# Experts' second product without the bias rows on PE; VectorE adds the bias at the copy

## Chip, cores and metric

One core of a Trainium2 chip runs the whole program. The metric is device time in microseconds; the kernel before takes 516.13 us (median of three runs, 515.54 to 520.06).

## What is computed

The program is one transformer block on 8 images of 192 channels and 16 x 16 positions: a delta-rule mixer, then a layer of eight experts over the 2048 tokens, of which each token uses two. Only the experts matter here:

```python
h = jax.nn.gelu(xf @ w_fc[j].T + b_fc[j], approximate=True)
y = h @ w_proj[j].T + b_proj[j]
out = out + comb[:, j:j + 1] * y
```

`xf` has 192 columns, `h` 768, `y` 192. The change is about `+ b_proj[j]`.

## The kernel before

The program has four stages, each a block in which the five engines run their own instruction lists and wait for each other by semaphores: the mixer's chunks, the scan, the routing, and the experts. The first two are not touched.

In the routing stage (line 1186 on) every token's two experts are found, and (token, expert) pairs are sorted into 23 slots of 256 rows, all rows of a slot belonging to one expert. `owner[0, s]` is the expert of slot s. SyncE meanwhile writes things to memory and loads them back in another layout: the tokens (`d_x`), the bias of the first product as two rows of float16, a high and a low part (`w_up[4]`), and the bias of the second product in the same way (`bpw`, two rows of 8 x 192).

In the expert stage (line 1428 on) each slot s goes through these steps:

- GpSimd gathers the slot's rows from memory (L1557). PE turns them in six transposes (`transposes`, L1440), VectorE copies them to `xs` (L1522), and ScalarE makes the rows that carry the first bias (L1498).
- PE's first product, `up`: for each of the six blocks of 128 hidden columns five matmuls over 256 rows (30 in all, L1454). ScalarE applies gelu to pairs of blocks (three, L1509), into `hw`. VectorE splits each pair into a float16 high part `hh` (L1532) and a low part `hl` (L1534), three of each per slot.
- PE's second product, `down`: a slot's 256 rows are two halves of 128, which are two column ranges of PSUM bank 6. First one matmul puts the bias into both halves (L1465: two rows of `ones` against the two rows of `bpw`, 384 columns). Then, block by block, three products (hh with the high weights, hl with the high weights, hh with the low weights) for each of the two halves: 36 matmuls of 192 columns (L1473). Before the first block of pair i it waits for `hl` of that pair (L1469).
- VectorE copies bank 6 to `yo` (L1541) and GpSimd scatters `yo` to memory in two indirect DMAs (L1570).

The order on PE is written out: `up(s + 1)`, `transposes(s + 2)`, `down(s)`. PE looks up the expert of the next slot with `value_load` (L1479), from which it works out the addresses of the weights. The order on VectorE is: the three splits of slot s, `rows_in(s + 2)`, the wait for `down(s)`, the copy to `yo`, then the splits of slot s + 1. VectorE works strictly in this order. In the last slots there is nothing left to prefetch: `down(21)` and `down(22)` follow `up(22)` directly.

After the last scatter the results are loaded per token, weighted and added by VectorE (L1548), and stored.

Of the kernel before, what the change touches and what calls it, by code (L numbers as in the profile page):

```python
# [18 lines left out]
B, C, L = 8, 192, 256  # L19
TP = 128  # L20
# [6 lines left out]
E, HID = 8, 768  # L27
# [25 lines left out]
def program(nc, x, consts, wqkvb, wo, gate, wfc, bias, wproj, out):  # L53
# [4 lines left out]
    with ctx:  # L58
# [16 lines left out]
        def dram(name, shape, dt=f32):  # L75
            return nc.dram_tensor(name, shape, dt, kind="Internal").ap()
# [6 lines left out]
        d_q = dram("d_q", (NT, TP, C))  # L83

        d_x = dram("d_x", (TP, NT, 2 * C), f16)
        d_b = dram("d_b", (2, E * (HID + C)), f16)
        d_y = dram("d_y", ((2 * NT + 6) * TP, C))


# [554 lines left out]
        CK, CT, CP = 0, 1, 2  # L644
        take = sb("take", [128, ST], u32)
        give = sb("give", [128, ST], u32)
        bpw = sb("bpw", [2, E, C], f16)
        ones = sb("ones", [128, TP], f16)
        ident16 = sb("ident16", [128, TP], f16)
        xb = [sb(f"xb{u}", [66, WIDE], f16) for u in range(2)]  # L650
# [28 lines left out]
        with ExitStack() as scan:  # L679
# [41 lines left out]
            with nc.Block() as block:  # L721
# [281 lines left out]
                def _(pe):  # L1003
# [141 lines left out]
                    turn_o(NC - 1, 1, NC // 2 - 1)  # L1145
                    project(NC - 1, 1, NC // 2 - 1)

        route = ctx.enter_context(ExitStack())

        def sbr(name, shape, dt=f32):  # L1150
# [35 lines left out]
        with nc.Block() as block:  # L1186

            @block.sync
            def _(sp):

                for k, part in enumerate((bqh, bql)):
                    sp.dma_start(d_b[k:k + 1, 0:E * HID].rearrange("a (q n) -> (a q) n", q=64), part[:, 0:E * HID // 64])\
                        .then_inc(s_bp, 16)
                    sp.dma_start(d_b[k:k + 1, E * HID:E * (HID + C)].rearrange("a (q n) -> (a q) n", q=64),
                                 part[:, E * HID // 64:E * (HID + C) // 64]).then_inc(s_bp, 16)
                with sp.Fori(0, B // 2) as r:
                    for u in range(4):
                        by_constant(sp, r + 1)
                        sp.wait_ge(r16_done[u], ONE + r + 1)
                        sp.dma_start(d_x[:, ds(4 * r + u, 1), :].rearrange("p t c -> p (t c)"), x16[u][:, :])\  # L1200
                            .then_inc(st_x[u], 16)
                sp.wait_ge(s_bp, ONE + 64)
                sp.dma_start(w_up[4][64:66, :, :].rearrange("p e n -> p (e n)"), d_b[:, 0:E * HID]).then_inc(s_bp, 16)
                sp.dma_start(bpw[:, :, :].rearrange("p e n -> p (e n)"), d_b[:, E * HID:E * (HID + C)]).then_inc(s_bp, 16)
                sp.wait_ge(s_bp, ONE + 96)
                for u in range(4):
                    sp.wait_ge(st_x[u], ONE + 16 * (B // 2))

# [219 lines left out]
        with nc.Block() as block:  # L1428

            @block.tensor  # L1430
            def _(pe):
                def transposes(s):
                    b = s % RB
                    pe.wait_ge(rw_ld[b], 32 * (s // RB + 1))
                    if s:
                        pe.wait_ge(xs_in, ONE + s)
                    for half in range(2):
                        for k in range(3):
                            at = k * WIDE + half * TP
                            last = nc.tensor.transpose(turned[:, at:at + TP], row[b][:, half, k * TP:(k + 1) * TP],  # L1440
                                                       ident16[:, :])
                    last.then_inc(xs_t, 1)

                def up(s, e):
                    u = s % 2
                    pe.wait_ge(xs_in, ONE + s + 1)
                    pe.wait_ge(xb_in, ONE + s + 1)
                    if s >= 2:
                        pe.wait_ge(hw_done, ONE + NP * (s - 1))
                    w = [t[0:66 if k == 4 else 128, ds(e, 1), :].rearrange("p e n -> p (e n)") for k, t in enumerate(w_up)]  # L1450
                    for m in range(HB):
                        for k in range(5):
                            x = xb[u][:, :] if k == 4 else xs[u][:, (k % 3) * WIDE:(k % 3 + 1) * WIDE]
                            last = nc.tensor.matmul(ps[:, NP * u + m // 2, (m % 2) * WIDE:(m % 2 + 1) * WIDE],  # L1454
                                                    w[k][:, m * 128:(m + 1) * 128], x, start=(k == 0), stop=(k == 4))
                        if m % 2:
                            last.then_inc(fc_done, 1)

                def down(s, e):
                    u = s % 2  # L1460
                    ph, pl, bias = (t[:, ds(e, 1), :].rearrange("p e n -> p (e n)") for t in (pjh, pjl, bpw))
                    y = [ps[:, 6, half * C:(half + 1) * C] for half in range(2)]
                    if s:
                        pe.wait_ge(yo_done, ONE + s)
                    nc.tensor.matmul(ps[:, 6, 0:2 * C], ones[0:2, :], bias.unsqueeze(1).broadcast_to([2, 2, C]),  # L1465
                                     start=True, stop=False, skip_group_check=True)
                    for m in range(HB):
                        if m % 2 == 0:
                            pe.wait_ge(hl_done, ONE + NP * s + m // 2 + 1)  # L1469
                        for k, (hs, ws) in enumerate(((hh, ph), (hl, ph), (hh, pl))):  # L1470
                            for half in range(2):
                                at = (m % 2) * WIDE + half * TP
                                last = nc.tensor.matmul(y[half], hs[u][:, m // 2, at:at + TP],  # L1473
                                                        ws[:, m * C:(m + 1) * C], start=False,
                                                        stop=(m == HB - 1 and k == 2), skip_group_check=True)
                    last.then_inc(dn_done, 1)

                def expert(s):
                    return pe.value_load(owner[0:1, s:s + 1], min_val=0, max_val=E - 1)  # L1479

                transposes(0)
                transposes(1)
                now = expert(0)
                up(0, now)
                for s in range(SL):
                    if s + 1 < SL:
                        after = expert(s + 1)
                        up(s + 1, after)
                    if s + 2 < SL:
                        transposes(s + 2)  # L1490
                    down(s, now)
                    now = after
# [23 lines left out]
            @block.vector  # L1516
            def _(dve):
                def rows_in(s):
                    dve.wait_ge(xs_t, ONE + s + 1)
                    if s >= 2:  # L1520
                        dve.wait_ge(fc_done, ONE + NP * (s - 1))
                    nc.vector.tensor_copy(xs[s % 2][:, :], turned[:, 0:3 * WIDE]).then_inc(xs_in, 1)  # L1522

                rows_in(0)
                rows_in(1)
                for s in range(SL):
                    u = s % 2
                    for i in range(NP):
                        dve.wait_ge(hw_done, ONE + NP * s + i + 1)
                        if s >= 2:  # L1530
                            dve.wait_ge(dn_done, ONE + s - 1)
                        nc.vector.tensor_copy(hh[u][:, i, :], hw[u][:, i, :]).then_inc(hh_done, 1)  # L1532
                        dve.wait_ge(hh_done, ONE + NP * s + i + 1)
                        nc.vector.tensor_tensor(hl[u][:, i, :], hw[u][:, i, :], hh[u][:, i, :], ALU.subtract)\  # L1534
                            .then_inc(hl_done, 1)
                    if s + 2 < SL:
                        rows_in(s + 2)
                    dve.wait_ge(dn_done, ONE + s + 1)
                    if s >= YB:
                        dve.wait_ge(s_ysc[s % YB], 32 * (s // YB))  # L1540
                    nc.vector.tensor_copy(yo[s % YB][:, :, :],  # L1541
                                          ps[:, 6, 0:2 * C].rearrange("p (a n) -> p a n", a=2)).then_inc(yo_done, 1)
                for i in range(NT // PT):
                    dve.wait_ge(ya_ld[i], ONE + 16)
                    for k, g in enumerate((g1, g2)):
                        dve.wait_ge(s_add, ONE + 2 * i + k)  # L1546
                        for t in range(i * PT, (i + 1) * PT):
                            last = nc.vector.scalar_tensor_tensor(r_sb[:, t, :], ya[t // HT][:, t % HT, k, :], g[:, t:t + 1],  # L1548
                                                                  r_sb[:, t, :], ALU.mult, ALU.add)
                        last.then_inc(s_add, 1)  # L1550
# [100 lines left out]
```

## Time and profile before

| | us |
|---|---|
| median of three runs | 516.13 |
| lowest, highest | 515.54, 520.06 |
| the profiled execution | 517.57 |
| its span, from the first to the last instruction | 515.8 |

The profiled execution's own time is 1.8 us over its span (work around the span) and 1.4 us over the median. Busy shares of the span: PE 73%, VectorE 59%, GpSimd 47%, ScalarE 38%. The expert stage fills about 315 to 500 us. A profile line names an instruction by its line in the kernel, its engine and operation, and what it writes and reads; the chain that ended last is followed back from the last instruction, each piece to what released it. Times in the timeline are us from the start of the span.

### The profile page before, as it was taken

How to read it: one execution, taken by the hardware profiler on the slowest of the kernel's cores; microseconds unless marked ns; L12 is line 12 of the kernel's file. 1: busy time of each engine (PE TensorE's matmuls, PEld its weight loads, DVE VectorE, ACT ScalarE, POOL GpSimd, SP SyncE). 2: the span in 40 equal slices, each digit the busy share in tenths (PEclk: the TensorE clock that was granted, in tenths of full speed). 3: DMA queues.
4: the chain of work that ended last, by engine and by line, in shares of the span. 5: the costliest groups of instructions: out<-in, count | busy, mean ns of one | idle time of the engine just before them, and what ended most of it. 6: DMA issues, size and time to landing. Idle time of an engine off the chain costs nothing. (4 is left out here: it accounts for less than half of the span.)

```text
span 515.8 us, 20237 instructions
## 1 busy us (share of the span) xinstructions
PE 376.1 (73%) x8195; PEld 309.1 (60%) x8195; DVE 302.0 (59%) x626; ACT 196.2 (38%) x436; POOL 242.1 (47%) x328
## 2 busy tenths in 40 slices
PE   0578989753369787999963521899999999999800
PEld 0355656542257576877753421699998899999700
DVE  2646576683124473677765884356667666666517
ACT  4456565541224453777763501222222222222100
POOL 1432214983499943455634403445565555553310
PEclk9968786776555775999985555699999999999965
DMA  5012236027892174777641301211211112321163
GB/s 199 0 47 96 92 131 180 26 96 198 196 290 81 50 170 161 227 240 229 193 140 35 94 0 24 54 39 57 62 60 58 58 55 55 63 58 37 34 231 151
DMA packets 38786, 54.98 MB, mean 107 GB/s; under 512 B 13190, under 2 KB 33190, under 8 KB 38600
## 3 DMA queue, kind: packets, MB, share of 16 engines
q1 hardware_dynamic: 30826, 29.42, 18.7%
q0 software_dynamic: 7616, 23.21, 15.8%
q10 hardware_dynamic: 288, 1.57, 0.7%
q8 instruction: 39, 0.64, 0.5%
q14 instruction: 17, 0.14, 0.1%
HBM read 35.47 MB, written 18.71 MB: 105 GB/s over the span
## 5 line engine op out<-in xcount | busy, mean ns | idle before, releaser
L1570 POOL DMA_INDIRECT d_y<-yo,give x46 | 46.5, 1010 | 70.7 <-DVE yo L1541 63.7
L1454 PE MATMUL ps<-xs,w_up 128*128 128x256 f16 x552 | 79.3, 277 | 0.3 <-issue 0.3
L1557 POOL DMA_INDIRECT row<-d_x,take x46 | 45.5, 989 | 38.3 <-POOLq L1186 24.6
L1454 PEld LDWEIGHTS ps<-xs,w_up 128*128 x552 | 54.3, 99 | 7.9 <-issue 0.5
L1498 ACT ACTIVATE xb<-xs 64x256 f16<-64x256 f16 x23 | 9.6, 417 | 114.1 <-DVE xs L1522 114.1
L1534 DVE TENSOR_TENSOR hl<-hw,hh 128x512 f16<-128x512 f32 x69 | 50.5, 732 | 2.3
L772 POOL TENSOR_SCALAR kx<-kvt,cst 128x192 f32<-128x192 f32 x32 | 30.8, 969 | 37.3 <-DMA kvt<-d_kv 29.6
L1473 PE MATMUL ps<-pjh,hh 128*128 x276 | 45.5, 247 | 0.8 <-DVE hl L1534 0.7
L1473 PE MATMUL ps<-pjh,hl 128*128 x276 | 45.3, 246 | 0.0
L1473 PE MATMUL ps<-pjl,hh 128*128 x276 | 45.3, 246 | 0.0
L1541 DVE COPY yo<-ps 128x384 f32<-128x384 f32 x23 | 12.8, 558 | 54.5 <-PE ps L1473 54.5
L1509 ACT ACTIVATE hw<-ps 128x512 f32<-128x512 f32 x69 | 35.9, 580 | 6.8 <-PE ps L1454 6.8
L1454 PE MATMUL ps<-xb,w_up 66*128 66x256 f16 x138 | 38.4, 279 | 0.0
L1532 DVE CAST hh<-hw 128x512 f16<-128x512 f32 x69 | 34.1, 494 | 3.8 <-ACT hw L1509 3.8
L576 PE MATMUL ps<-wqh,tTh 96*128 96x384 f16 (+1 forms) x64 | 26.0, 406 | 9.4 <-DVE tTl L478 7.6
L1026 PE MATMUL ps<-kvt,mb 32*32 32x32 f32 x1536 | 20.3, 214 | 12.4 <-issue 7.5
L311 POOL TENSOR_TENSOR r_sb<-x_sb,tw 128x384 f32<-128x384 f32 (+1 forms) x8 | 7.9, 993 | 43.4 <-DVE tw L467 43.4
L616 PE MATMUL ps<-kqT 16*32 16x64 f32 x1536 | 19.9, 231 | 10.9 <-DVE gm L513 9.2
L1026 PEld LDWEIGHTS ps<-kvt,mb 32*32 32x32 f32 x1536 | 18.3, 126 | 14.9 <-issue 14.3
L484 DVE TENSOR_REDUCE ssw<-sqw 128x48 f32<-128x768 f32 x8 | 7.6, 953 | 32.2 <-POOL sqw L321 32.2
L1473 PEld LDWEIGHTS ps<-pjh,hh 128*128 128x128 f16 x276 | 23.2, 98 | 5.3 <-issue 5.3
L576 PE MATMUL ps<-wqh,tTl 96*128 96x384 f16 (+1 forms) x64 | 26.1, 408 | 0.0
(222 smaller groups left out, 942.9 us busy)
## 6 DMA issues: line engine op xcount, KB each, us to landing
pjs<-wproj POOLq DMA_DIRECT2D x8, 576.0 KB, 7.2
d_kv<-kvw SPq DMA_DIRECT2D x8, 384.0 KB, 2.5
d_pt<-ptw SPq DMA_DIRECT2D x16, 192.0 KB
kvt<-d_kv SPq DMA_DIRECT2D x16, 192.0 KB, 3.5
pt<-d_pt SPq DMA_DIRECT2D x16, 192.0 KB, 3.1
x_sb<-wfc POOLq DMA_DIRECT2D x8, 384.0 KB, 5.4
fcs<-wfc POOLq DMA_DIRECT2D x8, 384.0 KB, 5.4
d_q<-qw SPq DMA_DIRECT2D x8, 192.0 KB, 2.7
```

Source lines behind the costliest of these rows:

```text
L576: last = nc.tensor.matmul(ps[:, bank, 0:width], ts[u][:, j, hf, :], ws[:, hf, first:first + width], start=(k == 0), stop=(k == 5))
L616: last = nc.tensor.matmul(ps[cols, 4 + q, 64 * a:64 * a + 64], kqT[j][rows, a, 0, cols], kqT[j][rows, a, :, cols], start=True, stop=True)
L772: last = nc.gpsimd.tensor_scalar(dst[:, :, a, :].rearrange("p g (h d) -> p g h d", d=D), src.rearrange("p (g h) d -> p g h d", g=HG), cst[ ...
L1026: last = nc.tensor.matmul(ps[rows, 4, 32 * h:32 * h + 32], mb[u][rows, h, :, :].rearrange("p c i -> p (c i)"), kvt[u][rows, h, :], start=T ...
L1454: last = nc.tensor.matmul(ps[:, NP * u + m // 2, (m % 2) * WIDE:(m % 2 + 1) * WIDE], w[k][:, m * 128:(m + 1) * 128], x, start=(k == 0), st ...
L1473: last = nc.tensor.matmul(y[half], hs[u][:, m // 2, at:at + TP], ws[:, m * C:(m + 1) * C], start=False, stop=(m == HB - 1 and k == 2), ski ...
L1509: nc.scalar.activation(hw[u][:, i, :], ps[:, NP * u + i, :], ACT.Gelu_apprx_tanh, scale=1.0 / WSCALE).then_inc(hw_done, 1)
L1532: nc.vector.tensor_copy(hh[u][:, i, :], hw[u][:, i, :]).then_inc(hh_done, 1)
L1534: nc.vector.tensor_tensor(hl[u][:, i, :], hw[u][:, i, :], hh[u][:, i, :], ALU.subtract)\
L1541: nc.vector.tensor_copy(yo[s % YB][:, :, :], ps[:, 6, 0:2 * C].rearrange("p (a n) -> p a n", a=2)).then_inc(yo_done, 1)
L1557: nc.gpsimd.indirect_dma_start(row[s % RB][:, half, :], None, d_x.rearrange("p t c -> (p t) c"), bass.IndirectOffsetOnAxis(ap=take[:, at:a ...
L1570: nc.gpsimd.indirect_dma_start(d_y, bass.IndirectOffsetOnAxis(ap=give[:, at:at + 1], axis=0), yo[s % YB][:, half, :], None).then_inc(s_ysc ...
```

## The change

The bias matmul of `down` goes, and with it the tile `bpw` and its trip through memory. The second bias goes to memory as float32 (`d_p`) and is loaded for all experts on all 128 partitions (`bp_all`, 128 x 1536 float32, 768 KB). In `down`, one half's 18 matmuls run to the end before those of the other half begin; the waits for `hl` are met while the first half runs, and each half's first matmul starts its accumulation. VectorE looks up the slot's expert with a `value_load` of its own after the wait for `down(s)`, and the copy from bank 6 becomes an addition of `bp_all[:, e]` to both halves.

```diff
-        d_b = dram("d_b", (2, E * (HID + C)), f16)
+        d_b = dram("d_b", (2, E * HID), f16)
+        d_p = dram("d_p", (1, E * C))
...
-        bpw = sb("bpw", [2, E, C], f16)
...
+        bp_all = sb("bp_all", [128, E, C])
         route = ctx.enter_context(ExitStack())
...
+                sp.dma_start(d_p.rearrange("a (q n) -> (a q) n", q=64), bq[:, E * HID // 64:E * (HID + C) // 64])\
+                    .then_inc(s_bp, 16)
                 for k, part in enumerate((bqh, bql)):
                     sp.dma_start(d_b[k:k + 1, 0:E * HID].rearrange("a (q n) -> (a q) n", q=64), part[:, 0:E * HID // 64])\
                         .then_inc(s_bp, 16)
-                    sp.dma_start(d_b[k:k + 1, E * HID:E * (HID + C)].rearrange("a (q n) -> (a q) n", q=64),
-                                 part[:, E * HID // 64:E * (HID + C) // 64]).then_inc(s_bp, 16)
...
-                sp.wait_ge(s_bp, ONE + 64)
+                sp.wait_ge(s_bp, ONE + 48)
                 sp.dma_start(w_up[4][64:66, :, :].rearrange("p e n -> p (e n)"), d_b[:, 0:E * HID]).then_inc(s_bp, 16)
-                sp.dma_start(bpw[:, :, :].rearrange("p e n -> p (e n)"), d_b[:, E * HID:E * (HID + C)]).then_inc(s_bp, 16)
-                sp.wait_ge(s_bp, ONE + 96)
+                sp.dma_start(bp_all[:, :, :].rearrange("p e n -> p (e n)"),
+                             d_p[0:1, :].broadcast_to([128, E * C])).then_inc(s_bp, 16)
+                sp.wait_ge(s_bp, ONE + 80)
...
                 def down(s, e):
                     u = s % 2
-                    ph, pl, bias = (t[:, ds(e, 1), :].rearrange("p e n -> p (e n)") for t in (pjh, pjl, bpw))
-                    y = [ps[:, 6, half * C:(half + 1) * C] for half in range(2)]
+                    ph, pl = (t[:, ds(e, 1), :].rearrange("p e n -> p (e n)") for t in (pjh, pjl))
                     if s:
                         pe.wait_ge(yo_done, ONE + s)
-                    nc.tensor.matmul(ps[:, 6, 0:2 * C], ones[0:2, :], bias.unsqueeze(1).broadcast_to([2, 2, C]),
-                                     start=True, stop=False, skip_group_check=True)
-                    for m in range(HB):
-                        if m % 2 == 0:
-                            pe.wait_ge(hl_done, ONE + NP * s + m // 2 + 1)
-                        for k, (hs, ws) in enumerate(((hh, ph), (hl, ph), (hh, pl))):
-                            for half in range(2):
+                    for half in range(2):
+                        for m in range(HB):
+                            if half == 0 and m % 2 == 0:
+                                pe.wait_ge(hl_done, ONE + NP * s + m // 2 + 1)
+                            for k, (hs, ws) in enumerate(((hh, ph), (hl, ph), (hh, pl))):
                                 at = (m % 2) * WIDE + half * TP
-                                last = nc.tensor.matmul(y[half], hs[u][:, m // 2, at:at + TP],
-                                                        ws[:, m * C:(m + 1) * C], start=False,
+                                last = nc.tensor.matmul(ps[:, 6, half * C:(half + 1) * C], hs[u][:, m // 2, at:at + TP],
+                                                        ws[:, m * C:(m + 1) * C], start=(m == 0 and k == 0),
                                                         stop=(m == HB - 1 and k == 2), skip_group_check=True)
                     last.then_inc(dn_done, 1)
...
                     dve.wait_ge(dn_done, ONE + s + 1)
                     if s >= YB:
                         dve.wait_ge(s_ysc[s % YB], 32 * (s // YB))
-                    nc.vector.tensor_copy(yo[s % YB][:, :, :],
-                                          ps[:, 6, 0:2 * C].rearrange("p (a n) -> p a n", a=2)).then_inc(yo_done, 1)
+                    e = dve.value_load(owner[0:1, s:s + 1], min_val=0, max_val=E - 1)
+                    nc.vector.tensor_tensor(yo[s % YB][:, :, :], ps[:, 6, 0:2 * C].rearrange("p (a n) -> p a n", a=2),
+                                            bp_all[:, ds(e, 1), :].broadcast_to([128, 2, C]), ALU.add).then_inc(yo_done, 1)
```

## Rows read from the trace of the kernel before

**Rows 1.** Page: the chain that ended last, shares of the span by line

```profile
PE ps L1454 15%; PE ps L1473 13%; DVE r_sb L1548 2%; PE ps L1440 2%; DMA x_sb<-d_y 1%; PE ps L1465 1%; DMA row<-d_x,take 1%; POOL row L1557 1%; DMA d_y<-yo,give 0%; POOL d_y L1570 0%; POOLq L1428 0%; DVE yo L1541 0%; DVEq L1428 0%; DVEq L1546 0%; SPq L1422 0%
```

**Rows 2.** Chain in order of time (start, length, what): one slot, the end

```profile
404.52 0.34 PE ps L1440 x6
404.86 0.26 PE ps L1465
405.12 3.08 PE ps L1473 x36
408.20 3.30 PE ps L1454 x30
411.50 0.34 PE ps L1440 x6
...
484.62 0.57 DVE yo L1541
```

**Rows 3.** Waits, 315 to 500 us: total, times, longest

```profile
DVE yo L1541 <- PE ps L1473: 54.5, 23, 2.8
...
PE ps L1473 <- DVE hl L1534: 0.7, 1, 0.7
```

**Rows 4.** Timeline of one slot (start, length, what, how many)

```profile
404.36 0.50 PE L1440 MATMUL ps<-ident,row 128*128 128x128 f16 x6
404.79 0.33 PE L1465 MATMUL ps<-bpw,ones 2*128 x1
405.06 0.34 PE L1473 MATMUL ps<-pjh,hh 128*128 x2
...
407.87 0.33 PE L1473 MATMUL ps<-pjl,hh 128*128 x2
...
408.24 0.56 DVE L1541 COPY yo<-ps 128x384 f32<-128x384 f32 x1 [2.43 <-PE ps L1473]
...
411.62 0.77 DVE L1534 TENSOR_TENSOR hl<-hw,hh 128x512 f16<-128x512 f32 x1
```

**Rows 5.** Timeline of the last two slots

```profile
477.99 0.56 DVE L1541 COPY yo<-ps 128x384 f32<-128x384 f32 x1 [2.69 <-PE ps L1473]
...
481.11 0.69 DVE L1534 TENSOR_TENSOR hl<-hw,hh 128x512 f16<-128x512 f32 x1
...
484.62 0.56 DVE L1541 COPY yo<-ps 128x384 f32<-128x384 f32 x1 [2.82 <-PE ps L1473]
...
487.95 0.69 DVE L1534 TENSOR_TENSOR hl<-hw,hh 128x512 f16<-128x512 f32 x1
...
488.79 0.34 PE L1473 MATMUL ps<-pjh,hh 128*128 x2
...
489.99 0.56 DVE L1541 COPY yo<-ps 128x384 f32<-128x384 f32 x1 [1.34 <-PE ps L1473]
```

**Rows 6.** Lines 1479, 1449, 1540, 1454: queue instructions (ns min/median/max, first and last start)

```profile
L1479 PEldq TENSOR_LOAD <-owner x23: 297/302/489, 324.6 to 476.4; - x23
L1479 PEldq FUSED_REGOPS  x23: 151/151/171, 325.1 to 476.8; - x23
L1479 PEldq SEQ_ASSERT  x23: 18/18/32, 325.4 to 477.0; - x23
...
L1449 PEldq EVENT_SEMAPHORE  x21: 51/51/51, 337.6 to 477.1; - x21
...
L1540 DVEq EVENT_SEMAPHORE  x20: 21/21/21, 356.1 to 488.0; - x20
...
L1454 PEldq FUSED_REGOPS  x138: 46/46/52, 325.6 to 480.3; - x138
```

**Rows 7.** Groups by shape (busy us, mean ns, idle before): one two-operand form reading PSUM

```profile
L510 DVE TENSOR_TENSOR ptw<-ps,cst 128x384 f32<-128x384 f32 x16 | 8.8, 551 | 3.5 <-PE ps L616 2.7 <-DVE beta L486 0.8
```

**Rows 8.** Waits of SyncE's queue in the routing stage

```profile
SPq L1186 <- PEq L1186: 20.2, 1, 20.2
```

**Rows 9.** DMA issues: KB each, us from issue to landing

```profile
ya<-d_y SPq DMA_DIRECT2D x1, 768.0 KB, 9.8
```

## The prediction

> **What bounds the kernel now.** I read the chain by line first. PE's lines carry it through the expert stage: the first product 15% of the span, the second 13%, the transposes 2%, the bias matmul 1% [rows 1]. The chain in order of time then shows why: from 335 to 481 us the same four pieces follow each other without a gap, transposes 0.34, bias 0.26, second product 3.08, first product 3.30, so 6.98 us from one slot to the next (404.52 to 411.50) [rows 2]. The waits agree. VectorE waits 23 times for PE, 54.5 us in all, and PE waits only once for VectorE's low part, 0.7 us [rows 3]; that is in the last slot. So PE sets the pace, and VectorE has some 2.4 us to spare in each slot. The question is how much of this spare time the change eats.
>
> For that VectorE's loop has to be read from the timeline. It copies bank 6 at 408.24, then makes three splits, and the third low part ends at 411.62 + 0.77 = 412.39, that is 4.15 us after the copy began [rows 4]. In the kernel before, the third pair is wanted by the 25th of the 36 matmuls, so nobody waits for it. At the end it is seen bare: low part done at 487.95 + 0.69 = 488.64, the 25th matmul at 488.79 (0.15 later), and the next copy 1.20 later at 489.99 [rows 5]. These 1.20 us are the last 12 matmuls and their drain.
>
> **PE's part.** With the bias matmul gone, the second product follows the transposes. Six transposes at 0.34 / 6 = 0.057 that begin at 404.36 would let it begin at 404.70; it begins at 405.06 [rows 2, 4]. So 0.36 us per slot go, more than the 0.16 that 384 columns take at the rate below, since gaps stand on both sides of the two-row matmul. From below, 0.16 is what the columns alone give back; I take 0.36, because waits at other places of the same queue leave no gap. PE alone would then need 6.62 us per slot. Running one half's 18 matmuls in a row costs nothing: 36 take 3.08 in turns, or 0.083 for 192 columns in steady state (405.06 to 407.87 is 17 pairs), and the first product already adds five in a row to the same columns at 3.30 / 30 = 0.110 for 256, the same rate per column [rows 2, 4].
>
> But the order moves a wait. One half touches all three pairs in its 18 matmuls, so the third pair is wanted by the 13th matmul instead of the 25th, with 24 matmuls still behind it. From the end of the third low part to the next copy there are now 0.15 + 1.20 + 12 x 0.083 = 2.34 us instead of 1.35 [rows 4, 5].
>
> **VectorE's part.** The addition in place of the copy costs nothing: a two-operand form from PSUM at the same 128 x 384 takes 0.551 on average, the copy 0.56 [rows 4, 7]. The lookup does cost. It stands behind the wait for the second product, and VectorE's queue goes in order, so its whole length lies between the end of `down(s)` and the addition; queued behind it are the splits of slot s + 1, on which PE waits. VectorE has no such lookup now, PE has 23. There the load takes 0.302, the check's arithmetic 0.151, the check 0.018, and an address 0.046. With the steps between them, the last one begins at 476.4 and the next instruction at 477.1, so 0.7; with an address and its step some 0.1 more [rows 6]. On PE it is hidden by matmuls that are already queued; on VectorE nothing is queued. From below: the four durations without steps, 0.52. From above: the first lookup on PE, 324.6 to the first address at 325.6, and 0.1 for that address, 1.1 [rows 6]. I take 0.80, the warm one, since 22 of 23 are warm there. Call it v.
>
> **The sum.** VectorE's loop from copy to copy becomes 4.15 + 2.34 + v = 6.49 + v. With v = 0.80 that is 7.29, over PE's 6.62, and over the 6.98 of before. So PE now waits inside the first half, some 0.7 us per slot. In detail, each against before:
>
> - Slot 0 comes before the loop closes: -0.36, and its addition is v late: +0.44.
> - Slots 1 to 20: 20 x (7.29 - 6.98) = +6.2.
> - Slot 21 has no transposes and less traffic: third low part at 481.11 + 0.69 = 481.80, 3.81 after its copy at 477.99; 3.81 + 2.34 + 0.80 = 6.95 against 484.62 - 477.99 = 6.63: +0.32 [rows 5].
> - Slot 22 is bound by VectorE already: 4.02 + 2.34 + 0.80 = 7.16 against 489.99 - 484.62 = 5.37: +1.79 [rows 5].
>
> Together +8.8 us (that is 23 v - 9.65). All of it moves the last scatter and what follows. The profiled execution took 517.57; it would take 526.3. The median of the runs is 1.4 lower at 516.13, so I predict 524.9.
>
> **Edits at nothing.** SyncE writes one small block less and loads 768 KB more. A load of that size lands in 9.8 us at the longest [rows 9], and SyncE idles 20.2 us at the end of this stage, waiting for PE's list to end [rows 8]. Without that cover it would cost up to 9.8.
>
> **Two rules of the Trainium skill.** A load into a queue's register took 0.302 us at the median here [rows 6]. The Trainium skill, DMA: Bandwidth & Descriptors, Latency and other measured facts, gives some 600 ns as its floor. The trace says half; by the page v would be 1.1, and the sum +15.7. The wait instruction lasts 21 ns on VectorE and 51 on PE [rows 6], so VectorE's queue looks no slower than PE's. The Trainium skill, Advanced Engine Details and Errata, Clock Domains, has VectorE's sequencer at 0.96 GHz and PE's at 1.2. By it v would be 0.80 x 1.25 = 1.0, an estimate from that page, and the sum +13.4; this rule speaks against the change, and stands among the rivals as a slower lookup.
>
> **Rivals.**
>
> - *The lookup is hidden* (faster). If it ran before the wait for `down(s)` ends, while VectorE idles its 2.4 us [rows 3, 4], v would be near 0; then VectorE's 6.49 lies under PE's 6.62, and 22 slots win 0.36 each, less 0.99 in slot 22 for the moved wait: -6.9, so 509.2. It decides from v = 0.42 down. For it: the queue reaches this place early. Against it: it is written behind the wait, and the other queue instructions stand in the order of the program. 0.10.
> - *The lookup costs as little as its bare parts*, v from 0.2 to 0.64, by which VectorE's loop ends within 0.3 us of the old 6.98. At 0.52: +2.3, 518.4. For it: the 21 ns of VectorE's wait instruction [rows 6]. 0.25.
> - *A slower lookup*, v from 0.95 to 1.1 or more: at 1.0 +13.4, 529.5; at 1.1 +15.7, 531.8. For it: the first, cold one on PE [rows 6]. 0.20.
> - *The wait goes to PE's queue*: the second half could work out its addresses again, which would load PE's queue and not VectorE. 12 address instructions more per slot at 0.046 and a step of some 0.08 (0.7 less the three durations, over three) are 1.5 us of queue time; it would end near the forecast too, with PE's gaps between the two products and not within the second. I count it with the forecast.
>
> **How the numbers follow.** My forecast, v between 0.64 and 0.95 and so 521 to 528, gets 0.45; the rivals 0.10, 0.25 and 0.20. 1% is 5.2 us, about what a measurement of this kernel can tell from no change. That makes 0.10 faster, 0.25 same, 0.65 slower. The range leaves out the hidden lookup and a few in a hundred at each end: 516.5 (v = 0.44) to 532 (v = 1.1).
>
> **What would show it.** Right: on PE a wait for `hl` (VectorE) in nearly every slot, of some 0.7 us, before the 13th matmul of the second product; the transposes followed at once by the second product; a period of 7.2 to 7.4; on VectorE a load, arithmetic and a check between the end of the second product and the addition, and an addition of 0.55. Wrong: if PE runs on without a gap at 6.6 per slot, the lookup is hidden; if the gap stands in front of the first product, it is PE's queue; if the routing stage ends later than its 315 us, the load of 768 KB is not hidden.

## The result and the profile after

The changed kernel takes 523.45 us (median of ten runs, 522.48 to 526.46); the kernel before, run beside it on the same chip, 518.25 (ten runs, 515.54 to 520.94). The ratio is 1.011, interval 1.0078 to 1.0141: slower by about 1%, as forecast in sign. The forecast was 524.9, in a range of 516.5 to 532.

| | before | after |
|---|---|---|
| profiled execution | 517.57 | 523.07 |
| its span | 515.8 | 521.0 |
| first gather to first copy to `yo` | 21.75 | 22.06 |
| mean period from copy to copy, slots 1 to 20 | 6.975 | 7.092 |
| slot 21 | 6.64 | 6.91 |
| slot 22 | 5.36 | 8.15 |
| expert stage, first gather (L1557) to last copy (L1541) | 173.25 | 178.96 |
| from the last copy to the end | 25.81 | 25.84 |

I compare the expert stage in itself, from its first gather to its last copy, because its beginning differs between executions of any kernel: the first gather started between 314.4 and 320.2 us in the executions shown below. The periods are taken from starts in nanoseconds, so a last digit can differ from that of two rounded lines. The stage grew by 5.7 us, and everything after it kept its length.

The chain that ended last by engine, in the kernel before:

```profile
PE 31%; DMA 2%; DVE 2%; issue 1%; POOL 1%; POOLq 0%; DVEq 0%; SPq 0%
```

The page of the changed kernel, busy times and the same chain:

```profile
PE 372.1 (71%) x8172; PEld 304.5 (58%) x8172; DVE 298.0 (57%) x626; ACT 196.1 (38%) x436; POOL 247.7 (48%) x328
...
DVE 12%; PE 11%; issue 9%; DVEq 3%; DMA 2%; POOL 1%; POOLq 0%; SPq 0%
```

PE lost 4 us of work (376.1 before) and the kernel became longer. In the chain of before PE had 31% and VectorE 2%; now VectorE has 12% and PE 11%, and VectorE's queue (DVEq, the lookup) stands in it with 3%.

The waits of the expert stage, 315 to 510 us (engine and line, what it waited for, total, times, longest):

```profile
DVE yo L1541 <- PE ps L1472: 59.4, 22, 4.1
...
PE ps L1472 <- DVE hl L1533: 8.7, 16, 2.6
```

PE waited once for VectorE's low part before, 0.7 us [rows 3]; now the profile lists 16 such waits, 8.7 us. The timeline of one slot shows where:

```profile
401.71 0.56 DVE L1541 TENSOR_TENSOR yo<-ps,bp_all 128x384 f32<-128x384 f32 x1 [2.62 <-PE ps L1472]
...
404.08 0.50 PE L1442 MATMUL ps<-ident,row 128*128 128x128 f16 x6
...
404.41 0.25 PE L1472 MATMUL ps<-pjh,hh 128*128 x1
...
404.87 0.69 DVE L1533 TENSOR_TENSOR hl<-hw,hh 128x512 f16<-128x512 f32 x1
...
405.32 0.25 PE L1472 MATMUL ps<-pjl,hh 128*128 x1
405.70 0.26 PE L1472 MATMUL ps<-pjh,hh 128*128 x1
...
407.68 0.25 PE L1472 MATMUL ps<-pjl,hh 128*128 x1
...
408.69 0.56 DVE L1541 TENSOR_TENSOR yo<-ps,bp_all 128x384 f32<-128x384 f32 x1 [2.67 <-PE ps L1472]
```

The second product follows the transposes at 404.41, 0.33 after they begin, where the bias matmul had made it 0.70 [rows 4]. The first twelve matmuls run at 0.083, the twelfth at 405.32. The 13th needs the third pair, whose low part ends at 404.87 + 0.69 = 405.56, and starts at 405.70, 0.30 late. This lateness stands in every slot from 1 to 21, between 0.30 and 0.61. The profile counts a wait only from the modelled end of the matmul before, so it lists no wait in seven of these slots, this one among them. In the slot after the next one it does:

```profile
419.21 0.25 PE L1472 MATMUL ps<-pjl,hh 128*128 x1
...
419.89 0.26 PE L1472 MATMUL ps<-pjh,hh 128*128 x1 [0.43 <-DVE hl L1533]
```

Back in the slot at 404: after the last matmul's start at 407.68 the addition starts at 408.69, 1.01 later; the copy came 0.29 after that matmul's start (408.24 less the last start at about 407.95) [rows 4]. The difference, 0.72, is the lookup. Its pieces on VectorE's queue (ns, shortest, median and longest):

```profile
L1540 DVEq TENSOR_LOAD <-owner x23: 300/303/558, 337.2 to 494.4; - x23
L1540 DVEq FUSED_REGOPS  x23: 190/190/206, 337.8 to 494.8; - x23
L1540 DVEq SEQ_ASSERT  x23: 23/23/35, 338.1 to 495.0; - x23
...
L1541 DVEq FUSED_REGOPS  x23: 57/57/65, 338.2 to 495.1; - x23
L1541 DVE TENSOR_TENSOR yo<-ps,bp_all x23: 557/558/559, 338.3 to 495.2; 128x384 f32<-128x384 f32 x23
```

The addition takes 558 ns, as long as the copy that it replaces.

### The profile page after: what moved, and what is told of

It is laid out like the page before. It is cut to its first block and busy times, and to the rows that moved or that the text cites. A ratio compares the mean times of both kernels' runs of the same rounds, so it can differ in the third digit from the quotient of the medians.

```text
span 521.0 us, 20281 instructions
## 1 busy us (share of the span) xinstructions
PE 372.1 (71%) x8172; PEld 304.5 (58%) x8172; DVE 298.0 (57%) x626; ACT 196.1 (38%) x436; POOL 247.7 (48%) x328
## 5 line engine op out<-in xcount | busy, mean ns | idle before, releaser
L1570 POOL DMA_INDIRECT d_y<-yo,give x46 | 50.1, 1089 | 72.3 <-DVE yo L1541 65.3
L1472 PE MATMUL ps<-pjh,hh 128*128 x276 | 69.0, 250 | 9.7 <-DVE hl L1533 8.7
L1472 PE MATMUL ps<-pjh,hl 128*128 x276 | 68.8, 249 | 0.0
L1472 PE MATMUL ps<-pjl,hh 128*128 x276 | 68.7, 249 | 0.0
L1557 POOL DMA_INDIRECT row<-d_x,take x46 | 46.0, 999 | 38.4 <-POOLq L1187 24.7
L1533 DVE TENSOR_TENSOR hl<-hw,hh 128x512 f16<-128x512 f32 x69 | 49.3, 715 | 2.4
L1541 DVE TENSOR_TENSOR yo<-ps,bp_all 128x384 f32<-128x384 f32 x23 | 12.8, 558 | 62.9 <-PE ps L1472 59.4
L1472 PEld LDWEIGHTS ps<-pjh,hh 128*128 128x128 f16 x276 | 27.2, 99 | 16.7 <-issue 15.2
L1472 PEld LDWEIGHTS ps<-pjl,hh 128*128 128x128 f16 x276 | 27.4, 99 | 0.3
L1472 PEld LDWEIGHTS ps<-pjh,hl 128*128 128x128 f16 x276 | 27.3, 99 | 0.0
L617 PEld LDWEIGHTS ps<-kqT 16*32 16x32 f32 x1536 | 17.0, 109 | 16.7 <-issue 16.3
```

The source lines that it names most:

```text
L617: last = nc.tensor.matmul(ps[cols, 4 + q, 64 * a:64 * a + 64], kqT[j][rows, a, 0, cols], kqT[j][rows, a, :, cols], start=True, stop=True)
L1472: last = nc.tensor.matmul(ps[:, 6, half * C:(half + 1) * C], hs[u][:, m // 2, at:at + TP], ws[:, m * C:(m + 1) * C], start=(m == 0 and k = ...
L1541: nc.vector.tensor_tensor(yo[s % YB][:, :, :], ps[:, 6, 0:2 * C].rearrange("p (a n) -> p a n", a=2), bp_all[:, ds(e, 1), :].broadcast_to([ ...
L1557: nc.gpsimd.indirect_dma_start(row[s % RB][:, half, :], None, d_x.rearrange("p t c -> (p t) c"), bass.IndirectOffsetOnAxis(ap=take[:, at:a ...
L1570: nc.gpsimd.indirect_dma_start(d_y, bass.IndirectOffsetOnAxis(ap=give[:, at:at + 1], axis=0), yo[s % YB][:, half, :], None).then_inc(s_ysc ...
```

## The experiments

Two theories stood against each other. **The loop**: VectorE's loop (splits, 13th matmul, the rest of the second product, lookup, addition) has outgrown PE's 6.61 us, and needs both the order of the halves and the lookup for that; either one alone fits under PE. **PE's order**: running one half behind the other, or its address instructions, costs PE itself. After the result a third question came up, why the steady period is 7.09 where the sum gave 7.29, and a fourth, why the last slot is 8.15 where it gave 7.16. Stage and periods below are read as in the table above, from each run's profiled execution.

### The lookup ahead of the wait

```diff
+                    e = dve.value_load(owner[0:1, s:s + 1], min_val=0, max_val=E - 1)
                     dve.wait_ge(dn_done, ONE + s + 1)
...
-                    e = dve.value_load(owner[0:1, s:s + 1], min_val=0, max_val=E - 1)
```

> The changed kernel with VectorE's lookup moved ahead of the wait for the second product; the order of the halves stays. Theory (the lookup of 0.72 us and the moved wait close VectorE's loop only together): loop 3.85 to 4.15 + 2.34 + 0.1 for the address = 6.3 to 6.6, under PE's 6.62, so a period of 6.6 in slots 1 to 21 (22 x -0.36) and +1 to +2 us in the last slot: 6 us faster than the kernel before (511 to 513 beside 518), PE with no wait for hl in the middle slots. Rival (the order of the halves by itself slows PE, the lookup is innocent): stays 4 to 6 us slower than the kernel before.

514.25 us against 519.11 of the kernel before beside it, ratio 0.9906 (0.9871 to 0.9941). The period is 6.62, PE's own, and the stage 166.36, 12.6 less than in the changed kernel. PE waits for the low part a single time, in the last slot (the waits of this run):

```profile
DVE yo L1541 <- PE ps L1472: 49.7, 23, 3.2
...
PE ps L1472 <- DVE hl L1533: 2.0, 1, 2.0
```

One line moved past a wait turns a loss of 1% into a gain of 1%, with the order of the halves left as it is. So neither the order nor PE's addresses cost anything in the steady slots; the place of the lookup decides.

### The halves in turns, the lookup left where it is

```diff
-                    for half in range(2):
-                        for m in range(HB):
-                            if half == 0 and m % 2 == 0:
-                                pe.wait_ge(hl_done, ONE + NP * s + m // 2 + 1)
-                            for k, (hs, ws) in enumerate(((hh, ph), (hl, ph), (hh, pl))):
+                    for m in range(HB):
+                        if m % 2 == 0:
+                            pe.wait_ge(hl_done, ONE + NP * s + m // 2 + 1)
+                        for k, (hs, ws) in enumerate(((hh, ph), (hl, ph), (hh, pl))):
+                            for half in range(2):
```

> The changed kernel with the two halves taking turns again as in the kernel before (no bias matmul, lookup behind the wait). Theory: loop 4.15 + 1.35 + 0.72 = 6.2, under PE's 6.62: period 6.6, the lookup costs 0.7 at the first and 0.7 at the last slot: 6 us faster than the kernel before. Rival (the lookup alone makes it slower): stays 4 to 6 us slower.

Here and in the next run each half still starts its own accumulation, and the second half's start falls between the first half's products; the work of every engine is unchanged. (The Trainium skill, PSUM — Partial Sum Buffer, The four PSUM rules, says that a starting matmul clears the accumulate bits over its whole bank, not over its own columns; by that the first half loses what its first matmul had put there. The profiles hold times and no sums, so they do not show whose share is missing.)

513.96 us, ratio 0.9904 (0.9867 to 0.9941); period 6.609. With the third pair wanted by the 25th matmul again the lookup lies in VectorE's spare time: its loop is 3.85 + 1.35 + 0.72 = 5.92, and it would be 6.22 with splits of 4.15. Undoing either part ends the loss.

### Both

The two edits above together.

> The changed kernel with both: halves in turns, lookup ahead of the wait. Theory: PE alone sets the pace, period 6.62, no price in the last slot: 23 x -0.36 = -8 us (510 beside 518), the fastest of all. If the bias matmul gives back only its 384 columns (0.16 us), period 6.8 and -4 us.

512.47 us, ratio 0.9877 (0.9839 to 0.9915); period 6.605, last slot 5.48, stage 165.24. In the steady slots it gains nothing on either edit alone, since each of them had already left PE as the bound. It gains in the last slot (5.48 against 7.03 and 7.43), where there is no first product to hide anything.

### The order alone, in the kernel before

```diff
-                    for m in range(HB):
-                        if m % 2 == 0:
-                            pe.wait_ge(hl_done, ONE + NP * s + m // 2 + 1)
-                        for k, (hs, ws) in enumerate(((hh, ph), (hl, ph), (hh, pl))):
-                            for half in range(2):
+                    for half in range(2):
+                        for m in range(HB):
+                            if half == 0 and m % 2 == 0:
+                                pe.wait_ge(hl_done, ONE + NP * s + m // 2 + 1)
+                            for k, (hs, ws) in enumerate(((hh, ph), (hl, ph), (hh, pl))):
```

> The kernel before with only the order of the halves changed (bias matmul and plain copy stay, no lookup). Theory: loop 4.15 + 2.34 = 6.49, under the 6.98 of this PE: period unchanged, +1 to +2 us in the last slot. Rival (the order itself slows PE): 4 us or more slower, the period of the middle slots over 7.0.

518.95 us, ratio 1.0002 (0.9966 to 1.0037); period 6.975, to the digit that of before. The last slot is 7.27 instead of 5.36, more than the 0.99 of the moved wait. Its rest is told with the last slot, below.

### A lookup alone, in the kernel before

```diff
                         dve.wait_ge(s_ysc[s % YB], 32 * (s // YB))
+                    e = dve.value_load(owner[0:1, s:s + 1], min_val=0, max_val=E - 1)
```

> The kernel before with only an idle lookup on VectorE behind the wait (its value is not used); bias matmul, copy and halves in turns stay. Theory (the lookup alone does not close the loop): 3.85 to 4.15 + 1.35 + 0.65 = 5.9 to 6.2, under 6.98: periods unchanged at 6.98, +0.65 in the last slot and +0.65 for the last copy, 1 to 1.5 us slower at most, not to be told from the kernel before by time. Rival (the lookup alone makes it slower): 4 us or more slower, periods over 7.0.

520.24 us, ratio 1.0046 (1.0007 to 1.0085); period 6.966. The lookup costs nothing in the steady slots. Here too the last slot, 7.22, took more than the lookup's own length.

### Order and lookup, with the bias still on PE

The two edits above together, in the kernel before.

> The kernel before, bias matmul and plain copy kept, with the new order of the halves and an idle lookup behind the wait (its value is not used). Theory (the two together close VectorE's loop, and the bias matmul's 0.36 us hide inside it): loop 3.85 to 4.15 + 2.34 + 0.65 = 6.85 to 7.15, so the larger of that and 6.98: periods of 6.98 to 7.15, +2 to +3.5 in the last slot, 4 to 5 us slower than the kernel before. Rival (the addition, or the missing bias matmul, makes the changed kernel slower): within 2 us of the order alone (518.9).

521.63 us, ratio 1.0071 (1.0038 to 1.0104). The period stayed at 6.968. VectorE's splits took 3.85 in every slot here, so its loop is 3.85 + 2.34 + 0.72 = 6.91, just under PE's 6.97, and PE is never idle from 330 to 480 us. The first line is that window here, the second the fall of the clock at the end (window, its length, busy us and count of PE, PEld, DVE, ACT and POOL, granted clock, DMA share, GB/s):

```profile
330.00:480.00 150.00, 150.00 (x1563) 135.07 (x1562) 88.84 (x169) 40.59 (x87) 86.01 (x77) 1.00 0.20 53
489.90:493.30 3.40, 3.31 (x21) 3.13 (x22) 0.00 (x0) 0.00 (x0) 0.00 (x0) 0.50 0.11 34
```

The same window of the changed kernel:

```profile
330.00:480.00 150.00, 143.83 (x1526) 129.79 (x1524) 90.35 (x165) 39.67 (x85) 80.05 (x76) 1.00 0.20 52
```

Of the 3.1 us by which the stage grew (176.33 against 173.25), 3.0 are slot 22 (8.35 against 5.36). So the order and the lookup did not close the loop here, and the 4 to 5 us expected became 3.5. By the same sum splits of 4.15 would make the loop 7.21, above 6.97, but no slot of this run had them; that the splits' length decides between a hidden loop and an open one is worked out here and not shown.

### Two lookups

```diff
                     e = dve.value_load(owner[0:1, s:s + 1], min_val=0, max_val=E - 1)
+                    e2 = dve.value_load(owner[0:1, s:s + 1], min_val=0, max_val=E - 1)
```

> The changed kernel with the lookup made twice, one behind the other; the second value is not used. Theory: all of the second lookup's 0.65 us (load, arithmetic, check, steps) stands in VectorE's loop: periods of 7.55 to 7.85 and 23 x 0.65 = 15 us more than the changed kernel, some 538. Rival (the lookup lies beside other work, the loop is closed by something else): less than half of it, under 531.

540.58 us (one run); period 7.768, 0.68 more in the mean than with one lookup. From the third low part to the addition most slots take 3.67 instead of 3.06, so a second lookup adds 0.61; the rest is in the splits (4.04 in the mean here) and in a few longer waits. The second lookup's pieces (it stands on the line after the first):

```profile
L1541 DVEq TENSOR_LOAD <-owner x23: 297/304/314, 340.4 to 512.4; - x23
L1541 DVEq FUSED_REGOPS  x23: 183/183/183, 340.7 to 512.7; - x23
L1541 DVEq SEQ_ASSERT  x23: 23/23/23, 340.9 to 512.9; - x23
```

So the whole of a lookup lies on the loop in the changed kernel. Load, arithmetic and check alone are 0.51, with the steps between them 0.61, and with the address and its step 0.72 in the changed kernel.

### All parts in a better order

Turns, the lookup ahead of the wait, and one start for both halves, so that every product is kept. The first two edits are those above; the third:

```diff
-                                                        ws[:, m * C:(m + 1) * C], start=(m == 0 and k == 0),
+                                                        ws[:, m * C:(m + 1) * C], start=(m == 0 and k == 0 and half == 0),
```

> Halves in turns, lookup ahead of the wait, and of the slot's 36 matmuls only the very first starts an accumulation: the other half's first matmul then finds its columns cleared by that start. Theory: the same time as with two starts (period 6.61, 6 to 8 us faster than the kernel before, 510 to 513 beside 518), with every product kept. If a start cleared only the columns that its matmul writes, the second half would add to what the slot before left there.

510.13 us against 518.15, ratio 0.9847 (0.9813 to 0.9881): the lowest median of all versions here, 2.5% below the changed kernel. The chain in order of time is that of before without the bias matmul [rows 2]:

```profile
400.99 0.34 PE ps L1442 x6
401.33 2.97 PE ps L1472 x36
404.30 3.30 PE ps L1456 x30
407.60 0.34 PE ps L1442 x6
```

6.61 from one slot to the next, without a gap, and the last slot is 5.48. Removing the bias matmul was thus worth 0.37 us per slot; the changed kernel gave it away.

### Plain stores in place of the scatters

To find why the splits take 3.85 in some slots and 4.15 in others, GpSimd's scatters were taken out of the changed kernel and SyncE stored the same rows in slot order, so the rows don't reach their places:

```diff
-                    pool.wait_ge(yo_done, ONE + s + 1)
+
+            @block.sync
+            def _(sp):
+                for s in range(SL):
+                    sp.wait_ge(yo_done, ONE + s + 1)
                     for half in range(2):
                         at = 2 * s + half
-                        nc.gpsimd.indirect_dma_start(d_y, bass.IndirectOffsetOnAxis(ap=give[:, at:at + 1], axis=0),
-                                                     yo[s % YB][:, half, :], None).then_inc(s_ysc[s % YB], 16)
-
-            @block.sync
-            def _(sp):
+                        sp.dma_start(d_y[at * TP:(at + 1) * TP, :], yo[s % YB][:, half, :]).then_inc(s_ysc[s % YB], 16)
```

> The changed kernel with GpSimd's 46 scatters replaced by plain stores from SyncE's queue in the order of the slots (the rows land in other places, so what is added up at the end is not the layer's result); the gathers stay on GpSimd. Theory (VectorE's splits take 3.85 or 4.15 us as GpSimd's descriptor writing for the scatters falls beside them or not): 3.82 to 3.85 in nearly all slots, periods of 6.9 instead of 6.9 to 7.3, 3 to 4 us less in the slots, and 1 to 2 us less after the last one. Rival (the two lengths come from something else, the gathers or the first product): both lengths stay, in about the same share of the slots.

514.04 us, ratio 0.9917 (0.9889 to 0.9945); the splits take 3.74 in every steady slot, the period 6.82 (3.74 + 2.34 + 0.72 = 6.80). That is below the 3.82 to 3.85 expected, so the stage is 5.5 us shorter than in the changed kernel instead of 3 to 4. VectorE's two kinds of split in this run (count, busy us, mean ns, idle before):

```profile
L1533 DVE TENSOR_TENSOR hl<-hw,hh 128x512 f16<-128x512 f32 x69 | 47.8, 692 | 2.4
L1531 DVE CAST hh<-hw 128x512 f16<-128x512 f32 x69 | 28.9, 419 | 4.2 <-ACT hw L1508 4.2
```

and in the changed kernel, with scatters:

```profile
L1533 DVE TENSOR_TENSOR hl<-hw,hh 128x512 f16<-128x512 f32 x69 | 49.3, 715 | 2.4
...
L1531 DVE CAST hh<-hw 128x512 f16<-128x512 f32 x69 | 33.0, 479 | 3.8 <-ACT hw L1508 3.6
```

The scatters, not the splits' own work, make the difference. Which instruction pays is seen in two neighbouring slots of the changed kernel, GpSimd's scatters first (at 409 in a slot of 3.85, at 416 in one of 4.15):

```profile
409.53 1.00 POOL L1570 DMA_INDIRECT d_y<-yo,give  x1 [1.61 <-DVE yo L1541]
410.83 1.50 POOL L1570 DMA_INDIRECT d_y<-yo,give  x1 [0.30 <-issue]
...
416.44 1.00 POOL L1570 DMA_INDIRECT d_y<-yo,give  x1 [1.53 <-DVE yo L1541]
417.74 0.98 POOL L1570 DMA_INDIRECT d_y<-yo,give  x1 [0.30 <-issue]
```

and VectorE's last four splits in the same two slots:

```profile
410.23 0.53 DVE L1531 CAST hh<-hw 128x512 f16<-128x512 f32 x1
410.79 0.69 DVE L1533 TENSOR_TENSOR hl<-hw,hh 128x512 f16<-128x512 f32 x1
411.40 0.42 DVE L1531 CAST hh<-hw 128x512 f16<-128x512 f32 x1
411.85 0.69 DVE L1533 TENSOR_TENSOR hl<-hw,hh 128x512 f16<-128x512 f32 x1
...
417.13 0.53 DVE L1531 CAST hh<-hw 128x512 f16<-128x512 f32 x1
417.70 0.77 DVE L1533 TENSOR_TENSOR hl<-hw,hh 128x512 f16<-128x512 f32 x1
418.38 0.57 DVE L1531 CAST hh<-hw 128x512 f16<-128x512 f32 x1
418.99 0.77 DVE L1533 TENSOR_TENSOR hl<-hw,hh 128x512 f16<-128x512 f32 x1
```

Where the second scatter takes 1.50, the splits beside it are as fast as without scatters. Where it takes 0.98, they are 0.08, 0.15 and 0.08 longer, 0.31 together. One of the two engines pays, and not only here: in every slot of every run with scatters the splits take 3.81 to 3.86 where the second scatter takes 1.48 to 1.51, and 4.02 to 4.17 where it takes 0.96 to 0.99. The 0.11 that is left between 3.85 and 3.74 is the second high part, 0.53 beside the first scatter in both slots and 0.42 without scatters. Both second scatters start 0.04 behind the split beside them (410.83 and 410.79, 417.74 and 417.70), so the trace doesn't show what decides which one; that stays open.

### Keeping PE busy before the last slot

```diff
+                    if s == SL - 1:
+                        for k in range(22):
+                            nc.tensor.matmul(ps[:, 7, 0:WIDE], w_up[0][:, 0, 0:128], xs[u][:, 0:WIDE], start=True, stop=True)
                     if s:
                         pe.wait_ge(yo_done, ONE + s)
```

> The changed kernel with 22 extra matmuls of 256 columns, whose result nobody reads, on PE while it waits for the last slot's first low part. Theory (in the last slot the granted clock falls to its lower level after PE had stood still for 2.6 us, and the matmuls at twice the spacing cost about 1 us): clock at its upper level to the end, last period 7.1 to 7.2 instead of 8.15, some 1 us less than the changed kernel. Rival (the fall has another cause): last period stays over 8.

First the last slot of the changed kernel, on the timeline:

```profile
487.01 0.56 DVE L1541 TENSOR_TENSOR yo<-ps,bp_all 128x384 f32<-128x384 f32 x1 [3.09 <-PE ps L1472]
...
488.88 0.25 PE L1472 MATMUL ps<-pjh,hh 128*128 x1 [2.63 <-DVE hl L1533]
...
490.34 0.69 DVE L1533 TENSOR_TENSOR hl<-hw,hh 128x512 f16<-128x512 f32 x1
...
491.18 0.34 PE L1472 MATMUL ps<-pjh,hh 128*128 x1
...
495.16 0.56 DVE L1541 TENSOR_TENSOR yo<-ps,bp_all 128x384 f32<-128x384 f32 x1 [4.12 <-PE ps L1472]
```

and in windows (the columns as above):

```profile
486.00:490.00 4.00, 0.94 (x11) 0.46 (x9) 2.92 (x6) 0.00 (x0) 1.85 (x2) 1.00 0.07 25
490.00:493.40 3.40, 3.34 (x21) 2.83 (x22) 1.00 (x2) 0.00 (x0) 0.08 (x1) 0.50 0.08 29
493.40:495.20 1.80, 0.99 (x12) 0.77 (x9) 0.04 (x1) 0.00 (x0) 0.00 (x0) 1.00 0.00 0
```

PE stands still for 2.63 us before the first matmul of slot 22 and is busy 0.94 of 4.00 us in all; then the granted clock is 0.50, that is 1.2 instead of 2.4 GHz, for 3.4 us. The third low part ends at 491.03 and the 13th matmul starts 0.15 later, as forecast, but from the low part's end to the addition it takes 495.16 - 491.03 = 4.13 instead of 2.34 + 0.72 = 3.06. With 22 unread matmuls in the pause, the clock stays at its upper level to the end:

```profile
484.00:492.00 8.00, 6.80 (x71) 5.58 (x68) 3.93 (x7) 0.00 (x0) 1.93 (x2) 1.00 0.08 27
```

The last slot takes 7.17 instead of 8.15. From the third low part to the addition it is 3.14 instead of 4.13, so the clock cost 1.0 us. That 7.17 is also the 7.16 of the forecast is partly luck: with the measured lookup of 0.72 the sum would be 7.08, and the cause of the 0.08 left over stays open. Over the whole kernel it doesn't show: 522.29 us, ratio 1.010 (1.0056 to 1.0144), an interval of about 2 us to either side. The clock fell near the end of all other runs in which the order of the halves or a lookup behind the wait was kept, which fits their last slots, longer than the moved wait and the lookup make them; only for the changed kernel was it tested. It did not fall in the kernel before, in the run with both edits, and in the better order, where the third pair is wanted late and no lookup stands in the way. The length of a pause alone does not tell the two groups apart. With both edits PE's longest pause near the end was 2.01 us and the clock stayed; with the lookup ahead it was 2.02 and the clock fell; with the order alone none was over 0.74 and it fell. What decides it stays open.

## Why the prediction was right, and where it was off

**Sign and mechanism: right.** PE's part became shorter by 0.37 us per slot (period 6.605 in the better order; 6.62 forecast), VectorE's loop became the bound, and PE now waits at the 13th matmul. The rival that the lookup is hidden is what the run with the lookup ahead built: its stage is 6.9 us shorter than that of before, which is the price that the rival had, -6.9 (that the totals agree is luck: its last slot took some 0.7 more than the moved wait, with the granted clock at 0.50 from 482 to 484 us, and its first gained about as much). The rival of address instructions on PE's queue is out: with the same halves and the same addresses the kernel with the lookup ahead runs at PE's 6.62. PE was late before the 13th matmul in every slot from 1 to 21, as forecast, but by 0.48 us in the mean instead of some 0.7, for the reasons in the third and fourth points below.

**The size was too large.** Forecast +8.8 us, measured +5.7 in the stage of the profiled execution and +5.2 between the medians. That 523.45 lies 1.5 from 524.9 is partly luck with the baseline: the runs of before beside it had their median 2.1 higher than the three of the forecast. By terms:

| | forecast | measured |
|---|---|---|
| slot 0 | +0.44 | +0.32 |
| slots 1 to 20 | +6.2 | +2.34 |
| slot 21 | +0.32 | +0.27 |
| slot 22 | +1.79 | +2.78 |

- *Slot 0* can't be judged: from the first gather to the first copy the executions shown here took 20.7 to 22.6, and kernels that are alike there differ by several tenths.
- *From the third low part to the next copy:* 2.34 + v. The measured 3.06 in most slots is 2.34 + 0.72. The moved wait was sized exactly.
- *The lookup, v:* 0.72 instead of 0.80, over twenty slots 1.6 us. The bounds from PE's queue (0.52 and 1.1) held it.
- *The splits, 4.15:* the mis-sized term. It was read from one slot of before and called VectorE's loop time, but it is the time beside GpSimd's scatters in the slower of two arrangements. Before, 4.15 stood in nearly every slot and nobody waited for it; after, the steady slots have 3.85 or 4.15, 4.01 in the mean. 20 x 0.14 = 2.8 us. A few waits of up to 0.14 more give 0.4 back: 6.2 - 1.6 - 2.8 + 0.4 = 2.2, against 2.34. The rows of before had the hint: the same low part takes 0.77 in [rows 4] and 0.69 in [rows 5], and slot 21's 3.81 was used in the sum for that slot alone. It would have been this term's lower bound: 20 x 0.34 = 6.8 us, by which the steady slots lose nothing. I had put bounds on v alone.
- *Slot 22:* 7.16 forecast and 8.15 measured; the 1.0 is the clock, as the run with PE kept busy shows. I looked for what VectorE delays and not for what PE's longer standstill does to PE.

The two misses go opposite ways, +1.0 in slot 22 and -3.9 in slots 1 to 20.

**The rival of a cheap lookup (518.4, 0.25)** had a loop near the old 6.98 for its result. The loop is indeed nearer to that than to 7.29, but through the splits, not through the lookup: v lies above the 0.64 at which that rival ended.

**Rules weighed ahead of the result.** The load took 0.303 us on VectorE, as on PE [rows 6]; the Trainium skill, DMA: Bandwidth & Descriptors, Latency and other measured facts, with its 600 ns, is not borne out, and the 15.7 us with it. The check's arithmetic took 190 ns where PE took 151, and an address 57 where PE took 46, a ratio of 1.26 and 1.24. The Trainium skill, Advanced Engine Details and Errata, Clock Domains, has 1.25 there, so the trace agrees for register arithmetic. But the lookup as a whole was 0.72 and not 1.0: the load, its largest part, didn't become longer.

**The edits at nothing** were that. The addition takes 558 ns, the copy took 558. SyncE waited 3.1 us for the load of `bp_all` and then still 18.4 us for PE's list (20.2 before [rows 8]); its waits in the routing stage:

```profile
SPq L1187 <- PEq L1187: 18.4, 1, 18.4
...
SPq L1187 <- DMA bp_all<-d_p: 3.1, 1, 3.1
```

## What to carry to other kernels

Work taken from the engine that sets the pace is only won if the other engine's loop, measured from its own copy to its own next copy, still fits under the shorter period; here 5.5 us under 6.98 became 6.91 to 7.21 over 6.61, by two delays that would each have fitted alone. A lookup that needs nothing from the awaited result belongs ahead of the wait: the same lookup cost 0.72 us per slot behind the wait, and with it ahead the steady slots ran at PE's own pace. And when a slack term is about to become the bound, its duration needs bounds too, since nobody waited for it in the trace of before.

## What the hardware showed that was not expected

- A scatter that GpSimd issues and a split on VectorE slow one another: the same scatter takes 1.0 or 1.5 us, the same splits 0.42, 0.53 or 0.57 and 0.69 or 0.77, and without scatters every split has its shorter time (419 and 692 ns in the mean). The Trainium skill, GPSIMD Engine Reference, Key points, says that GpSimd shares its SBUF interfaces with VectorE and that instructions with two SBUF inputs contend; the low part has two and agrees. The high part has one and was slowed most; whether it runs in the two-port mode that the page also names, no run shows.
- A standstill of PE of 2.63 us with short spells of work around it was followed by 3.4 us at half the granted clock, when the last 30 matmuls of the stage were left; 21 of them ran in that stretch, some 0.16 us apart instead of 0.083. In before PE was busy for 4.40 of the last 6.00 us before its last copy, and the clock stayed at 1.00. It fell after shorter pauses too (none over 0.74 us with the order alone) and stayed after one of 2.01 us (both edits).
- The two-row bias matmul between full ones cost 0.37 us per slot, where its 384 columns alone take 0.165 at the neighbours' rate (17 pairs of 192 columns in 2.81 us) [rows 2, 4].
